# A decoder layer with 4-bit weights: VectorE's product of codes and scales moved within the step

### What does this kernel compute?

```python
def _mxfp4_matmul(x, codes, scales, block_size=32):
    w = codes * jnp.repeat(scales, block_size, axis=0)
    return x @ w
q = _mxfp4_matmul(x, wq_codes, wq_scales) + bq      # k and v alike
scores = jnp.einsum('bqhd,bkhd->bhqk', q, k) / jnp.sqrt(128)
attn = softmax(scores, axis=-1)
out = jnp.einsum('bhqk,bkhd->bqhd', attn, v).reshape(B, S, 2048)
return _mxfp4_matmul(out, wo_codes, wo_scales) + bo
```

### Which lines change?

VectorE's `make` of the step moves from behind the inverse sums, ahead of `low_qk`, to behind `maxima`, ahead of `low_o`. Nothing else differs.

```diff
@@ -1613,8 +1613,6 @@
                 if 0 <= n + 1 < STEPS:
                     inverse_sums(n + 1)
                 tail(PER * n + 1)
-                for c in groups_at(n):
-                    make(c)
                 tail(PER * n + 2)
                 if n + 3 < STEPS:
                     low_qk(n + 3)
@@ -1624,6 +1622,8 @@
                     low_v((n + 2) // 2)
                 if 0 <= n + 2 < STEPS:
                     maxima(n + 2)
+                for c in groups_at(n):
+                    make(c)
                 tail(PER * n + 5)
                 if 0 <= n < STEPS:
                     low_o(n)
```

### What does the profiler show before the change?

One profiled execution on the slowest core, in us unless ns is written; L12 is line 12 of the kernel. 1 busy time (PEld: TensorE's weight loads), 2 busy tenths in 40 slices (PEclk: granted clock), 3 DMA queues, 4 the chain that ended last, 5 costly groups with the idle time before them and its releaser, 6 DMA issues.

```text
span 457.1 us, 9065 instructions
## 1 busy us (share of the span) xinstructions
PE 421.5 (92%) x3127; PEld 394.9 (86%) x3127; DVE 341.2 (75%) x792; ACT 293.2 (64%) x760; POOL 250.7 (55%) x326
## 2 busy tenths in 40 slices
PE   5779999899999999999999999999999987999684
PEld 2768999799999999999989999989899986787473
DVE  1376946988887876778879878799889875675766
ACT  2275534577777679987778778778769764453421
POOL 5184423499988776877445463055575432724333
PEclk9998979999999999999999999999999998999869
DMA  4517899345565666001333341026423000000011
GB/s 137 138 52 230 190 132 239 94 87 111 115 108 118 139 176 210 2 1 47 94 95 114 113 106 27 1 70 102 122 66 93 2 1 0 1 1 0 2 47 46
DMA packets 41171, 39.21 MB, mean 86 GB/s; under 512 B 7165, under 2 KB 39645, under 8 KB 40669
## 3 DMA queue, kind: packets, MB, share of 16 engines
q1 hardware_dynamic: 38120, 36.62, 33.2%
q0 software_dynamic: 2624, 1.72, 2.3%
q10 hardware_dynamic: 380, 0.30, 0.2%
HBM read 35.39 MB, written 3.22 MB: 84 GB/s over the span
## 4 chain that ended last, share of the span: by engine, by line
PE 59%; DVE 15%; ACT 9%; POOL 8%; issue 7%; DMA 1%; ACTq 0%; POOLq 0%; DVEq 0%
PE qk_ps L658 5%; PE qk_ps L660 4%; PE qk_ps L659 4%; PE ptp L717 4%; PE out_ps L658 3%; PE score L658 3%; PE score L659 3%; PE score L660 3%; PE o_ps L658 3%; PE o_ps L660 3%; PE o_ps L659 3%; PE out_ps L660 3%; PE out_ps L659 3%; PE v_ps L658 2%; PE v_ps L659 2%
## 5 line engine op out<-in xcount | busy, mean ns | idle before, releaser
L516 POOL TENSOR_SCALAR prob<-prob,rinv 128x256 f32<-128x256 f32 x128 | 82.2, 678 | 114.5 <-DVE rinv L1315 114.4
L503 POOL TENSOR_TENSOR w_lo<-code,w_hi 128x512 fp32r<-128x512 f32 x55 | 79.8, 1453 | 29.8 <-ACT w_hi L1060 29.5
L658 PE MATMUL qk_ps<-xt_hi,w_hi 128*128 128x256 f32 x256 | 79.4, 310 | 6.7 <-DVE qk_lo L1321 3.0
L1321 DVE SCALAR_TENSOR_TENSOR qk_lo<-qk_ps,bias,qk_hi 128x256 fp32r<-128x256 f32 x128 | 55.8, 477 | 24.7 <-ACT qk_hi L1091 24.2
L660 PE MATMUL qk_ps<-xt_hi,w_lo 128*128 128x256 f32 x256 | 73.5, 287 | 0.0
L659 PE MATMUL qk_ps<-xt_lo,w_hi 128*128 128x256 f32 x256 | 73.4, 287 | 0.0
L1099 ACT ACTIVATE o_hi<-o_ps,bias 128x256 fp32r<-128x256 f32 x64 | 30.5, 477 | 58.2 <-PE o_ps L660 58.0
L1081 ACT ACTIVATE prob<-score,negmax 128x256 f32<-128x256 f32 x128 | 59.9, 478 | 7.6 <-DVE negmax L1333 7.4
L1091 ACT ACTIVATE qk_hi<-qk_ps,bias 128x256 fp32r<-128x256 f32 x128 | 54.0, 477 | 14.9 <-PE qk_ps L660 14.7
L658 PEld LDWEIGHTS qk_ps<-xt_hi,w_hi 128*128 128x128 f32 x256 | 49.8, 194 | 8.3 <-DVE qk_lo L1321 4.0
L1333 DVE TENSOR_REDUCE negmax<-score 128x2 f32<-128x512 f32 x64 | 43.6, 682 | 10.6 <-PE score L660 10.0
(11 more groups left out here) (302 smaller groups left out, 1288.2 us busy)
## 6 DMA issues: line engine op xcount, KB each, us to landing
code<-in_L_attn_wq_codes SPq DMA_DIRECT2D x14, 256.0 KB, 2.6
code<-in_L_attn_wv_codes SPq DMA_DIRECT2D x14, 256.0 KB, 2.6
code<-in_L_attn_wo_codes SPq DMA_DIRECT2D x14, 256.0 KB, 2.8
scal<-in_L_attn_wo_scales SPq DMA_DIRECT2D x56, 64.0 KB, 2.5
scal<-in_L_attn_wq_scales SPq DMA_DIRECT2D x52, 64.0 KB, 3.6
code<-in_L_attn_wk_codes SPq DMA_DIRECT2D x13, 256.0 KB, 2.7
scal<-in_L_attn_wk_scales SPq DMA_DIRECT2D x52, 64.0 KB, 3.7
scal<-in_L_attn_wv_scales SPq DMA_DIRECT2D x52, 64.0 KB, 3.4
```

What stands on the lines that cost most here:

```text
L503: pool.tensor_tensor(weights(c, w_lo_sb), code[c % STAGES][:, :], weights(c, w_hi_sb).bitcast(F32), ALU.subtract).then_inc(w_lo["pool"], 1)
L516: pool.tensor_scalar(prob[n % 2][:, q, :], prob[n % 2][:, q, :], rinv[n % 2][:, q:q + 1], 1.0, ALU.mult, ALU.mult).then_inc(prob_made, 1)
L658: pe.matmul(dst, lh, rh, start=start, stop=False)
L1321: dve.scalar_tensor_tensor(qk_lo[n % 2][:, m, :], qk_ps[:, m, :], bias[:, at:at + 1], qk_hi[n % 2][:, m, :].bitcast(F32), ALU.add, ALU.sub ...
```

### How fast was the old version?

| what | before |
|---|---|
| time, median of 3 runs | 460.72 us (459.81 to 461.65) |
| the profiled execution | 458.85 us, its span 457.1 us |
| busy: PE, DVE, ACT, POOL | 92%, 75%, 64%, 55% |
| granted TensorE clock, mean | 0.972 of full speed |
| transposes of the probabilities, first and last start | 27.0 and 377.2 us |
| steps 0 to 9 (27.0 to 91.2 us) | 7.1 us a step |
| steps 9 to 32 (91.87 to 204.5 us) | 4.9 us a step |
| steps 32 to 63 (204.5 to 378.6 us) | 5.6 us a step |
| 91 to 172 us: PE, DVE, ACT busy | 80.8, 66.6, 60.7 us |
| 206 to 272 us: PE, DVE, ACT busy | 63.5, 55.6, 49.8 us |
| low part of the values on DVE (every second step) | 0.67 us |

### Did it help?

Change in run time: +12.7%.

The kernel with the change takes 518.6 us (median of 4 runs, 517.2 to 520.8) beside 460.3 us of the kernel before on the same chip (458.6 to 461.7): ratio 1.127, 95% interval 1.122 to 1.133. It is slower by 58 us.

The account below looks back on a forecast made before the run. TensorE bounded the attention's middle at 4.75 us a step; a closed loop of 5.85 us through ScalarE and VectorE would replace it. Losses of 19, 25 and 5 us sum to 49, so 510 us, range 488 to 532.

Parts of the forecast that it names:

- open before the change: Waits through ScalarE and VectorE in attention steps: the loop was said to be open before and closed by the move.
- the codes had long been ready for ScalarE: Middle of attention, before the change: ScalarE idles 1.37 us for TensorE while the codes it splits have long been ready.
- The rival, that o comes late to TensorE's projection: Rival for the run with the cast behind o: o on time again, back to 458 to 470 us; no chance given.
- That TensorE sets the pace in the middle, 4.75 us a step: Middle of the attention part, before the change: TensorE bounds it, with o following itself every 4.75 us.
- A turn of the circle, forecast at 5.85 us: Loop through ScalarE and VectorE: 5.60 us, 5.94 with low part of v, less 0.1 overlap: 5.85, 1.1 over TensorE.
- For steps 9 to 25 19 us were forecast: Steps 9 to 25, 4.75 us each before: 17 times 1.1 us lost, 19 us.
- The 24 steps with side work of the later layers: Steps 32 to 43 and 48 to 59: from 5.6 to about 6.65 us a step, 24 times 1.05, 25 us.
- 0.8 us of side work a step: Steps 32 to 43 and 48 to 59: side work on both engines partly in the loop, estimated 0.8 us a step.
- The opening, 5 us forecast: First eight or ten steps, already 7.1 us each and set by other waits: may lose 5 us in all.
- The sum of 49 us: Whole kernel: losses of 19, 25 and 5 us, nothing given back in the tail, so 510 us.
- The strongest way to the other side: Unseen slack, a cast finding its product ready, breaks the loop: 457 us; chances 0.03 same, 0.03 faster.

### Why was the prediction right, and where it was off?

**The main cause.** Moving VectorE's product behind the maxima made a circle of waits through two engines, whose lists are worked off in order, longer than TensorE's step. In each step ScalarE casts the codes ahead of the high part of o, and so ahead of the next step's probabilities, exponentials and queries and keys; the cast waits for the product; and the product now stood behind the maxima and the low parts of those same queries and keys. A turn of the circle takes 5.86 us with a low part of v and 5.27 without, where TensorE needs 4.75 us, so from step 9 on each of the steps with a product grew, by 15.1, 16.7 and 19.0 us in the three stretches, and the stretches without one changed by 0.2 us or less. The opening grew by 8.2 us; there the chain of work that ended last also runs through a load of scales of 17.6 us, and its path stays open. With the product left late and ScalarE's cast moved to the next step, the kernel took 474.5 us in place of 518.6, a ratio to before of 1.034 in place of 1.127, so the waiting cast made at least some 43 of the 58 us. That run also moved GpSimd's low part of the weights behind its normalising; with both moves and the product at its early place the kernel took 466.6 us, 2.1% over the kernel before, so by themselves they are a cost and no gain. That ScalarE cannot pass the waiting cast by is what the Trainium skill says in "PSUM — Partial Sum Buffer", section "Engine vs sequencer instructions" (the queues of ScalarE, VectorE and GpSimd are strict FIFO); the trace agrees, as ScalarE idled 2.26 us until the cast at 127.47 us, while TensorE had started the last matmul of its next input at 125.5 us.

**The circle was there before, but short.** The forecast called it open before the change. But the product stood behind the inverse sums even then, these need the exponentials, and the exponentials stand behind the high part of o:

```profile
117.16 0.17 DVE L1315 RECIPROCAL rinv<-rowsum 128x2 f32<-128x2 f32 x1 [0.23 <-ACT prob L1081]
```

From the high part of o at 115.19 us to the cast at 117.95, with 0.52 us from a cast to the next o (127.47 to 127.99 in the kernel after), a turn is an estimated 3.3 us, which 4.75 us of TensorE hid. What the move did was to put the low parts of queries and keys, the low part of v and the maxima on it. The forecast also read that the codes had long been ready for ScalarE; in its own step VectorE's product ran from 117.24 to 117.91 us and the cast began at 117.95. The slack was ScalarE's 1.37 us of waiting for TensorE and not an early product.

**The length of the circle sets the time.** Two steps of the product toward its old place took out what stood between, and the time followed: ahead of the maxima (0.6 us less a turn) 489.4 us, ahead of the low part of v as well 464.6 us, where a turn of 4.67 us is under TensorE's pace. (The first is a single run.) The rival, that o comes late to TensorE's projection, fell: with the cast behind o TensorE's wait for it shrank from 20.4 to 5.1 us and the kernel still took 500.1 us.

Point by point, for a forecast of 510 us (488 to 532) against 518.6 measured:

- That TensorE sets the pace in the middle, 4.75 us a step, and that nothing else changes in the steps without a product or behind the attention: right, the differences there are 0.6 us or less.
- A turn of the circle, forecast at 5.85 us: 5.27 and 5.86 by turns, a mean of 5.56. The sum took durations of neighbours end to end; on VectorE and ScalarE the next instruction starts before the last one's recorded end (maxima 0.68 us long, 0.59 to the product's start), so starts have to be subtracted, not durations added. For steps 9 to 25 19 us were forecast and 15.1 came: the stretch took a mean of 5.74 us a step, and before the change 4.86 and not 4.75, as some of its steps took 5.3 us even then.
- The 24 steps with side work of the later layers, forecast at 6.65 us a step against 5.6 before and 25 us in all: this was the mis-sized term. They took 7.0 (32 to 43) and 7.4 us (48 to 59) against 5.6 and 5.8 before, 35.7 us in all. The estimate put 0.8 us of side work a step on the circle; the trace shows 7.2 us in the mean less the clean 5.56, about 1.7.
- The opening, 5 us forecast: 8.2. The sum of 49 us against 58 thus had one term too large (19 for 15.1) and two too small (25 for 35.7, 5 for 8.2).
- The strongest way to the other side, that slack breaks the circle and the time stays at 457 us: it did not happen, the cast waited 54 times, 149.5 us in all.

Why the side work weighed double: on the chain that ended last in these 24 steps, the side work of ScalarE and VectorE itself takes 33 us, 1.4 a step, and TensorE another 22 us. In some steps the side work makes a round trip of its own between the two engines. ScalarE's timeline in one of them:

```profile
244.92 1.02 ACT L1134 ACTIVATE s_t<-out_ps,round_bias,q_inv 128x256 f32<-128x256 f32 x2 [0.84 <-DVE q_inv L1399]
245.83 0.84 ACT L1091 ACTIVATE qk_hi<-qk_ps,bias 128x256 fp32r<-128x256 f32 x2
```

ScalarE waits 0.84 us for VectorE's inverse scale of the later layer, and the queries and keys stand behind; that step took 7.46 us. In another step it is TensorE that comes last:

```profile
263.21 0.57 ACT L1074 CAST pt_hi<-ptp 128x512 fp32r<-128x512 f32 x1
263.68 0.70 ACT L1140 ACTIVATE q_t<-out_ps,round_bias 128x512 bf16<-128x512 f32 x1
...
265.96 0.84 ACT L1091 ACTIVATE qk_hi<-qk_ps,bias 128x256 fp32r<-128x256 f32 x2 [0.67 <-PE qk_ps L660]
...
269.54 0.62 ACT L1060 CAST w_hi<-code 128x512 fp32r<-128x512 f32 x1 [1.99 <-DVE code L1296]
...
270.43 0.58 ACT L1074 CAST pt_hi<-ptp 128x512 fp32r<-128x512 f32 x1
```

The step takes 7.22 us (263.21 to 270.43), 1.36 over the clean 5.86. Of this 0.58 us is the side work itself (263.68 to the exponentials at 264.26), and 0.79 us is that the queries and keys start 1.70 us behind the exponentials and not 0.91: this time TensorE's projection came last, and waiting for it is on the circle as well. The forecast put too little side work on the circle and none of these waits.

### What carries over to other kernels?

Before moving an instruction on an engine off the critical path, look at who waits for it and at what stands behind the waiting instruction in that engine's list; if the moved work depends, through both lists, on what stands behind, there is a circle, and once its turn is longer than the busiest engine's step, its length sets the step. Measure a circle by differences of starts in the timeline and compare it with the pace of the busiest engine: here it cost nothing at 4.67 us against 4.75 in the steps without side work (with side work 7 us were lost even so) and about 0.5 and 1.1 us a step at 5.27 and 5.86. Moving the consumer within its step did little (with the cast behind the high part of o the kernel was still 9.2% over the kernel before); moving it a step on broke the circle, and with GpSimd's reordering that it came with had a price of 2.1%.

### What did the runs show of the hardware that was not expected?

The move made instructions shorter while it made the kernel slower. GpSimd's normalising of the probabilities, first from the page of the kernel before, then of the kernel after (mean ns is the second number behind the bar):

```profile
L516 POOL TENSOR_SCALAR prob<-prob,rinv 128x256 f32<-128x256 f32 x128 | 82.2, 678 | 114.5 <-DVE rinv L1315 114.4
```

```profile
L516 POOL TENSOR_SCALAR prob<-prob,rinv 128x256 f32<-128x256 f32 x128 | 61.7, 493 | 81.7 <-DVE rinv L1315 81.7
```

The normalising fell from a mean of 678 to 493 ns and VectorE's product (the 40 of line 1296) from 831 to 693 ns, 26 us of engine time in all (20.5 and 5.5). Before, the product started right behind the inverse sums, together with the normalising that these release: at 93.50 us a product took 1.86 us, while two normalisings from 93.75 took 1.94. With the product late the same pair of normalisings takes 0.94 us. The Trainium skill, "SBUF — State Buffer", section "SBUF: two separate sides", names the means: a VectorE instruction with two SBUF inputs and a GpSimd instruction that reads SBUF take one shared pair of ports in turn, for a whole instruction each. The trace agrees: before, the 46 pairs of normalisings that ran beside a product took 1.41 us in the mean, the 18 others 0.97. Those 26 us did not shorten the kernel: it ended 58 us later all the same.

GpSimd's low part of the weights also fell, from a mean of 1453 to 1279 ns, but for another reason. Before, 16 of the 55 took 1.82 to 1.89 us and the others at most 1.46, and all 16 began while GpSimd's instruction ahead of them was still running (at 110.95 us one took 1.85 us, and the one ahead ended at 111.48); eight of the 16 met no product. So a recorded length can hold the rest of the instruction ahead.

The share of TensorE's busy time said little of the loss: in the kernel after PE is busy for 85% of the span and most of its slices still show 7 to 9 tenths, though it holds only 21% of the chain.
